# Eight shuffle transfers a head pair, a rebuilt end, and half-height queries and projections in a cross-attention kernel

**Profiler page.** One profiled execution on the slowest core, in us unless ns is written; L12 is line 12 of the kernel. 1 busy time (PEld: TensorE's weight loads), 2 busy tenths in 40 slices (PEclk: granted clock), 3 DMA queues, 4 the chain that ended last, 5 costly groups with the idle time before them and its releaser, 6 DMA issues.

```text
span 138.9 us, 2576 instructions
## 1 busy us (share of the span) xinstructions
PE 128.3 (92%) x910; PEld 90.8 (65%) x910; DVE 105.8 (76%) x159; ACT 75.7 (55%) x192; POOL 85.7 (62%) x126
## 2 busy tenths in 40 slices
PE   7999799999789699999999998999997979999992
PEld 7877587559558467766666565667664666676771
DVE  0396754999997845996997899499799759996092
ACT  4143661966758543755838548693992393453110
POOL 7508939799989857196786957839495243005140
PEclk9999999999999999999999999999999999999999
DMA  4999949999999899688889999989996991000004
GB/s 93 249 310 214 110 89 247 256 164 221 240 246 231 197 238 225 169 183 218 204 237 257 237 237 291 233 242 253 237 241 183 251 256 34 5 0 0 0 0 151
DMA packets 25356, 25.87 MB, mean 186 GB/s; under 512 B 16864, under 2 KB 20576, under 8 KB 25344
## 3 DMA queue, kind: packets, MB, share of 16 engines
q1 hardware_dynamic: 22976, 21.93, 67.0%
q0 software_dynamic: 1456, 2.77, 8.8%
q10 hardware_dynamic: 912, 1.02, 2.4%
HBM read 10.50 MB, written 0.52 MB: 79 GB/s over the span
## 4 chain that ended last, share of the span: by engine, by line
PE 56%; SPq 13%; DVE 12%; DMA 6%; ACT 6%; ACTq 3%; issue 2%
SPq L276 13%; PE ctxb L986 10%; PE score L970 9%; DMA spread<-turned 6%; DVE neg_max L653 6%; PE proj L996 6%; DVE turned L669 5%; PE ctxb L941 4%; PE score L1124 4%; ACT probs L450 4%; PE score L813 3%; ACTq L276 3%; PE foldb L906 3%; PE foldb L921 2%; PE score L1150 1%
## 5 line engine op out<-in xcount | busy, mean ns | idle before, releaser
L388 POOL TENSOR_SCALAR probs<-probs,row_inv 128x512 f32<-128x512 f32 x64 | 44.0, 738 | 27.2 <-DVE row_inv L659 27.2
L450 ACT ACTIVATE probs<-score,neg_max 128x512 f32<-128x512 f32 x64 | 43.3, 687 | 31.6 <-DVE neg_max L653 26.9
L653 DVE TENSOR_REDUCE neg_max<-score 128x2 f32<-128x1024 f32 x32 | 37.6, 1216 | 13.1 <-PE score L970 13.1
L970 PE MATMUL score<-k_t,q_t 64*128 64x256 f32 x256 | 32.7, 391 | 1.4 <-ACT probs L450 1.3
L669 DVE STREAM_TRANSPOSE turned<-probs 128x1024 f32<-128x1024 f32 x28 | 33.0, 1217 | 0.0
L970 PEld LDWEIGHTS score<-k_t,q_t 64*128 64x128 f32 x256 | 23.2, 186 | 8.7 <-ACT probs L450 3.3
L380 POOL DMA_DIRECT2D wo<-in_L_xattn_Wo_dram x32 | 28.1, 1020 | 0.0
L986 PE MATMUL ctxb<-spread,kv 128*64 128x256 f32 x192 | 22.0, 382 | 2.7 <-DMA spread<-turned 2.7
L986 PEld LDWEIGHTS ctxb<-spread,kv 128*64 128x64 f32 x192 | 13.3, 137 | 10.9 <-DMA spread<-turned 4.6
L941 PE MATMUL ctxb<-hq_t,m 128*128 128x512 f32 x28 | 13.7, 611 | 0.0
L450 ACT ACTIVATION_READ_ACCUMULATOR probs<-score,neg_max 128x1 f32 x64 | 13.0, 203 | 0.0
(11 more groups left out here) (144 smaller groups left out, 147.2 us busy)
## 6 DMA issues: line engine op xcount, KB each, us to landing
spread<-turned SPq DMA_DIRECT2D x107, 128.0 KB, 3.6
wo<-in_L_xattn_Wo_dram POOLq DMA_DIRECT2D x32, 64.0 KB, 4.4
wq<-in_L_xattn_Wq_dram SPq DMA_DIRECT2D x1, 1280.0 KB, 12.1
bulk<-in_L_ffn_pweight_dram SPq DMA_DIRECT2D x2, 512.0 KB, 5.3
bulk<-in_L_ffn_nweight_dram SPq DMA_DIRECT2D x2, 512.0 KB, 5.9
bulk<-in_L_xattn_w_kc_q_dram SPq DMA_DIRECT2D x4, 192.0 KB, 8.2
spread<-turned ACTq DMA_DIRECT2D x5, 128.0 KB, 4.0
wq<-in_L_xattn_Wq_dram SPq DMA_DIRECT2D x1, 512.0 KB, 8.4
```

The source lines that it names most:

```text
L388: pool.tensor_scalar(p, p, row_inv[:, j:j + 1], 1.0, ALU.mult, ALU.mult).then_inc(norm_made, 1)
L450: act.activation(probs[:, j, :], score[u % 2][:, h, :], ACT.Exp, bias=neg_max[:, j:j + 1], accum_out=row_sum[:, j:j + 1]).then_inc(exp_mad ...
L653: dve.tensor_reduce(neg_max[:, j:j + 2], score[u % 2][:], axis=AX, op=ALU.max, negate=True)\
L970: product = pe.matmul(score[u % 2][:, h, half * S:half * S + S], q_t[rows, i % 2, b, tt * P:tt * P + P], k_t[rows, b, half * S:half * S + ...
```

**Old kernel.**

| what | value |
|---|---|
| time, median of 3 (lowest to highest) | 139.96 us (138.22 to 140.7) |
| the profiled execution: its time, its span | 140.7 us, 138.9 us |
| TensorE busy | 128.3 us, 92% |
| VectorE busy | 105.8 us, 76% |
| GpSimd busy | 85.7 us, 62% |
| ScalarE busy | 75.7 us, 55% |
| chain that ended last | PE 56%, SP issuing transfers 13%, DVE 12%, DMA 6%, ACT 6%, ACT issuing transfers 3% |
| shuffle transfers issued by SP / by ACT | 107, 3.6 us to landing / 5, 4.0 us |
| loads of `wo` by GpSimd | 32 issues of 64 KB, 1020 ns each |

**Task.**

```python
x = x + attention(layernorm(x), ctx)
x = x + ffn(layernorm(x))
# attention, for each head h
scores = einsum('bhsr,bhlr->bhsl', q_r, k_r)
attn = softmax(scores, axis=-1)
ctx_c = einsum('bhsl,bld->bhsd', attn, kv_rope)
out = einsum('bhsd,hkd->bshk', ctx_c, w_kc_kv).reshape(b, s, H * K) @ Wo.T
# ffn
soft = sigmoid(pweight) - sigmoid(nweight)
weight = einsum('oin,n->oi', soft, exps * mask) * scale[0]
bias = bit_ste(einsum('on,n->o', pbias - nbias, bexps), 4) * biasscale[0]
```

**Patch.** A pair's shuffle is eight transfers of 256 KB instead of sixteen of 128 KB: for each half of the pair (one batch, four of eight tiles) and each source group of 32 partitions, one transfer writes all 128 partitions. A half is sent once its tiles are turned, and the context product of a batch waits only for its half. The loads of `wo` are 16 of 128 KB instead of 32 of 64 KB, at other times. In the last pair the first batch is turned and shuffled too; only four tiles are transposed by TensorE, and for them a copy of `kv` with another order of rows is made by four transfers. ScalarE issues no shuffle transfers. The small scale and bias work and the difference of the two tanh weights go from VectorE to GpSimd. For pairs 3 to 6 the queries of pair i + 1 and projections of pair i - 3 are made as products of 64 rows, one on the upper and one on the lower half of the array, into different banks. The order of the end is new.

```diff
-    return 16 * 16 * (i // 2 + 1)
+    return G * 16 * (i // 2 + 1)
...
-            def spread_probs(i):
-                sp.wait_ge(probs_turned, SLOTS * (i + 1))
-                if i >= 2:
+            def spread_probs(i, half):
+                tiles = slice(4 * half, 4 * half + 4)
+                sp.wait_ge(probs_turned, SLOTS * i + 2 * half + 2)
+                if i >= 2 and half == 0:
                     sp.wait_ge(long_made, contexts_count(i))
-                for g, k in BLOCKS[SHARED if i == SECOND else 0:]:
-                    spread_block(sp, i, g, k)
+                for g in range(G):
+                    sp.dma_start(spread[i % 2][:, g, tiles, :, :].rearrange("p j l r -> p (j l r)"),
+                                 turned[i % 2][g * BK:g * BK + BK, :, tiles, :, :].rearrange("c k j l r -> c k (j l r)"))\
+                      .then_inc(probs_spread[i % 2][half], 16)
 
 
             load_wk(sp, 0)
@@ -311,12 +308,19 @@
             load_wk(sp, 3)
             sp.dma_start(wkv[:], wkv_dram).then_inc(ld_wkv, 16)
             for i in range(LASTP):
-                spread_probs(i)
+                for half in range(2):
+                    spread_probs(i, half)
+                if i == 0:
+                    for b in range(B):
+                        sp.wait_ge(kv_made[b], 1)
+                    for k in range(G):
+                        sp.dma_start(kv_turned[k * BK:k * BK + BK, :, :], kv[k:P:G, :, 0:DC]).then_inc(kv_moved, 16)
...
+            spread_probs(LASTP, 0)
...
-            def load_wo(p, j):
-                pool.dma_start(wo[j * BK:j * BK + BK, p, :, :, :], wo_dram[j, :, :, 2 * p:2 * p + 2, :])\
-                    .then_inc(ld_wo[p], 16)
+            def load_wo(p, h):
+                pool.dma_start(wo[:, p, h, :, :], wo_dram[:, :, :, 2 * p + h, :]).then_inc(ld_wo[p], 16)
...
+            def ffn_scales():
+                pool.wait_ge(mask_made, 1)
+                pool.wait_ge(ld_small, 16 * 7)
+                link(pool.tensor_scalar(bits[:, 3, :], mask_t[:], 0.5, 0.5, ALU.mult, ALU.add))
+                link(pool.tensor_tensor(bits[:, 3, :], bits[:, 3, :], bits[:, 0, :], ALU.mult))
+                pool.tensor_scalar(bits[:, 3, :], bits[:, 3, :], scales[:, 0:1], 0.5, ALU.mult, ALU.mult)\
+                    .then_inc(scales_made, 1)
...
+            def ffn_difference(ot):
+                pool.wait_ge(tanh_made, 2 * ot + 2)
+                pool.tensor_tensor(pw[:, ot, :], pw[:, ot, :], nw[:, ot, :], ALU.subtract).then_inc(difference_made, 1)
...
-                    for j in range(K // BK):
-                        if i == 0:
-                            load_wo(half, j)
-                        elif i < LASTP and j // 2 == half:
-                            load_wo(i + 1, j)
+                    if i == 0:
+                        for h in range(2):
+                            load_wo(half, h)
+                    elif i == 2:
+                        for p in (3, 4):
+                            load_wo(p, half)
+                    elif i < SECOND:
+                        load_wo(2 if i == 1 else i + 2, half)
+                    if i == 5 and half == 1:
+                        ffn_scales()
+                    elif i == SECOND:
+                        ffn_difference(half)
...
+            def take_split_queries(p):
+                act.wait_ge(long_made, queries_count(p - 1))
+                act.activation(q_t[:, p % 2, 1, :], fold_bank[:, 0:S], ACT.Copy)
+                act.activation(q_t[:, p % 2, 0, :], ctx_bank[:, 0:S], ACT.Copy).then_inc(long_taken, 1)
...
-            act.wait_ge(probs_turned, SLOTS * LASTP)
-            act.wait_ge(long_made, contexts_count(SECOND))
-            for g, k in BLOCKS[:SHARED]:
-                spread_block(act, SECOND, g, k)
             exponentials(u + 2)
...
+            take_late_contexts(SECOND, 0, 1)
+            take_late_contexts(SECOND, 1, 2)
+            for j in range(TT * 2, TILES):
+                take_transposed(j)
+            take_late_contexts(LASTP, 0, 3)
             act.wait_ge(ffn_w_transposed, 1)
             act.activation(w_ffn_t.rearrange("p t d -> p (t d)"), ffn_w_bank, ACT.Copy)\
                .then_inc(ffn_w_taken, 1)
-            take_hidden(0)
-            take_hidden(1)
             take_late_contexts(LASTP, 1, 4)
-            take_hidden(2)
-            take_hidden(3)
+            for t in range(T):
+                take_hidden(t)
...
-            ffn_difference(0)
+            turn_two(v, 0)
             inverses(v + 1)
-            ffn_scales()
+            turn_two(v, 1)
             ffn_weights(0)
-            ffn_difference(1)
-            ffn_weights(1)
 
...
+            def half_height(bank, stationary, moving, start, stop):
+                return pe.matmul(bank, stationary, moving, start=start, stop=stop, skip_group_check=True)
+            def queries_and_projections(i):
+                p, old = i + 1, i - 3
+                upper, lower = slice(0, 64), slice(64, P)
+                query_bank = [ctx_bank[:, 0:S], fold_bank[:, 0:S]]
+                def query_part(rows, t, b, start):
+                    return half_height(query_bank[b], m[rows, p, t, :], hq_t[rows, t, b, :], start, t == DT - 1 and not start)
+                def projection_part(rows, b, tt, start):
+                    return half_height(out_bank[b][:, tt * D:tt * D + D], ctx_t[rows, (TT * b + tt) * P:(TT * b + tt) * P + P],
+                                       n_all[rows, old, :], start and tt == 0, False)
+                pe.wait_ge(long_taken, contexts_count(i - 1))
+                pe.wait_ge(fold_taken, values_count(i - 1))
+                for t in range(DT):
+                    query_part(upper, t, 0, t == 0)
+                    last = query_part(lower, t, 1, t == 0)
+                last.then_inc(query_half, 1)
+                for tt in range(TT):
+                    projection_part(upper, 0, tt, old == 0)
+                    last = projection_part(lower, 1, tt, old == 0)
+                last.then_inc(projection_half, 1)
+                pe.wait_ge(query_half, old + 1)
+                for t in range(DT):
+                    query_part(upper, t, 1, False)
+                    last = query_part(lower, t, 0, False)
+                last.then_inc(long_made, 1)
+                pe.wait_ge(projection_half, old + 1)
+                for tt in range(TT):
+                    projection_part(upper, 1, tt, False)
+                    last = projection_part(lower, 0, tt, False)
...
+                        if (i, b) != (LASTP, 1):
+                            rows, columns = kv[:, b * LT + lt, h * DC:h * DC + DC], spread_columns(i, b, h, lt)
+                        else:
+                            rows, columns = kv_turned[:, b * LT + lt, :], probs_t[:, lt, h * S:h * S + S]
...
-            transpose_probs(0)
-            transpose_probs(1)
-            transpose_probs(2)
-            projections(LASTP - 2)
-            transpose_probs(3)
-            pe.wait_ge(probs_taken, 1)
             values_side(LASTP)
-            late_contexts(SECOND, 0)
-            transpose_probs(4)
-            transpose_probs(5)
-            late_contexts(LASTP, 0)
-            transpose_probs(6)
-            transpose_probs(7)
-            pe.wait_ge(probs_taken, 7)
+            pe.wait_ge(exp_made, TILES * LASTP + 6)
             pe.wait_ge(bias_made, 1)
             for ot in range(DT):
                 last = pe.matmul(bias_bank[:, ot * P:ot * P + P], b_col[:, ot:ot + 1].broadcast_to([P, P]),
                                  ident[:], start=True, stop=True)
             last.then_inc(bias_spread, 1)
-            late_project_tile(0, 0)
-            late_project_tile(0, 1)
+            projections(LASTP - 2)
+            late_contexts(SECOND, 0)
             late_contexts(SECOND, 1)
-            pe.wait_ge(probs_taken, TILES)
+            for j in range(TT * 2, TILES):
+                transpose_probs(j)
+            late_project(SECOND, 0)
+            late_project(SECOND, 1)
+            late_contexts(LASTP, 0)
+            pe.wait_ge(probs_taken, 3)
             pe.wait_ge(ffn_w_made, DT)
             for it in range(DT):
                 for ot in range(DT):
                     last = pe.transpose(ffn_w_bank[:, it * D + ot * P:it * D + ot * P + P],
                                         w_ffn[:, ot, it * P:it * P + P], ident[:])
             last.then_inc(ffn_w_transposed, 1)
+            late_contexts(LASTP, 1)
+            late_project(LASTP, 0)
+            late_project(LASTP, 1)
             transpose_hidden(0)
             transpose_hidden(1)
-            late_contexts(LASTP, 1)
             ffn(0)
-            late_project_tile(1, 0)
-            late_project_tile(1, 1)
+            transpose_hidden(2)
             ffn(1)
-            transpose_hidden(2)
             transpose_hidden(3)
             ffn(2)
             ffn(3)
```

(103 more changed lines are left out.)

42 lines of the change are left out of this document (8 added, 34 removed).

**Predicted.** The prediction took TensorE to bound the kernel while pairs 3 to 6 are scored, with most to win at the end. Its terms, 0.5 + 1.6 + 2.4 - 1.0 - 0.5 = 3.0 us, gave 136.9 us, range 134.3 to 139.9.

**Effect.** Run time went up by 25.6%.

The kernel after the change takes 176.12 us (173.56 to 180.22, 12 executions) against 140.37 us (138.22 to 143.27, 12 executions) before. The ratio is 1.256, with a 95% interval of 1.248 to 1.264: slower by a quarter, 35.8 us between the medians.

The account below looks back on a forecast made before the run.

Parts of the forecast that it names:

- a chance of 0.08 for slower: Whole kernel: 0.08 for slower by over 2%, beside 0.55 for faster by over 2% and 0.37 for within 2%.
- TensorE to be the bound while pairs 3 to 6 are scored: Scoring of pairs 3 to 6: TensorE's products in the chain follow each other without a gap.
- the added transfers near the end: Near the end: 1 MB more at 231 GB/s, about 4.5 us, landing before TensorE finishes pair 6's contexts and transposes.
- strongest way to the other side: At the end: delayed normalising and finely cut transfers make TensorE wait some 2.5 us for shuffles; time stays 139.5 us.
- fewer and earlier shuffle transfers bring little in the middle: Scoring of pairs 3 to 6: shuffle transfers bring little, as TensorE's products in the chain run without a gap.
- The half-height products, counted at 0.5 us: Pairs 3 to 6: starts after a set of another height win 0.1 to 0.2 us a pair, 0.5 us for four.
- The end, counted at 1.6 + 2.4 - 1.0 us: End: 1.6 us idle time and 2.4 us for four transposed tiles go; later last-layer small products cost 1.0 us.
- the 0.95 us wait for the shuffle of pair 5: From 106 to 113 us: TensorE's wait for that shuffle goes, within the 1.6 us of idle time counted.
- GpSimd's added work, counted at 0.5 us: Just ahead of pair 6's normalising: scale work moved to GpSimd may hold the normalising up by some 0.5 us.
- the sum of 3.0 us: Whole kernel: total gain forecast, 0.5 + 1.6 + 2.4 - 1.0 - 0.5 = 3.0 us.

**Why the prediction was wrong.**

The prediction was 136.9 us, with a range of 134.3 to 139.9 and a chance of 0.08 for slower. The measured time is 176.12 us.

**The main cause, which the sum had no term for.** The change also reshapes the loads of `Wo`: 16 transfers of 128 KB to all 128 partitions in place of 32 of 64 KB to 32 partitions. Their source is walked with four column blocks outermost. With these loads alone put back, the kernel after takes 133.07 us; with these loads alone put into the kernel before, it takes 174.6 us, beside 141.4. So the loads account for the whole loss, and for the gain of the rest that it hides.

**What in this form is slow.** It is the size of the outermost dimension of the source. With 16 in place of 4 there, and the same 128 partitions, 1,024 pieces of 128 bytes and 128 KB, the kernel after took 133.26 us. With 4 in place of 256 there, in loads of 32 KB to 32 partitions, the kernel before went from 142.55 to 167.58 us; part of that may be GpSimd's longer issuing, but TensorE's wait for shuffles rose from 1.6 to 16.2 us. With 4 outermost, four or fewer packets of `Wo` are in flight for 97% of the time the loads take (in the kernel before 62%). That fits a load carried by four of the sixteen transfer engines; which engine a packet ran on was not recorded. The Trainium skill says this on the page "DMA: Bandwidth & Descriptors", section "Why a DMA increments its semaphore by 16 and not by 1": the transfer uses the largest number of engines up to 16 that divides the slowest dimension of both sides. By that rule, 128 and 4, or 32 and 4, give four engines, 128 and 16, or 32 and 256, sixteen; the eight kernels measured here, three of the first kind and five of the second, agree, in their times and in their packets in flight.

**How it reaches the end.** With `Wo` loads in flight a shuffle transfer of 256 KB landed after 8.1 us at 133 GB/s in all (from 112 to 120 us), without them after 4.7 us at 235 GB/s (from 134 to 153 us). The issuing of one took 1.6 us in the middle, with the old loads put back 1.1 us. TensorE waited 23.6 us for shuffles, before 2.7 us. After five of the seven waits its granted clock was at the lower level, 1.2 GHz: sixteen records of the context product took 3.68 us (once 3.37) in place of 1.95, and these products were busy for 9.5 us more (31.5 against 22.0). The two together are 20.9 + 9.5 = 30.4 of some 36 us; another part lies ahead of the first shuffles, where TensorE waited 3.8 us for a weight whose load had been late. That all of it follows from the `Wo` loads is shown by the run with them put back.

What slows the shuffle's packets is not shown. Two things come together in all three slow kernels. `Wo` moves through few packets at a time, and 1,536 packets of 128 bytes appear that no other kernel has. In the kernel after these took 315 us of engine time, more than twice the 143 us of the packets that carry `Wo`. No run has one of the two without the other.

**The step that failed.** The prediction has no term for the reshaped loads: it put them at nothing, without a reason, and they cost 43 us (176.12 against 133.07). It could do so because it took TensorE to be the bound while pairs 3 to 6 are scored, its products in the chain following each other without a gap, so that nothing the transfers did there would show. In the kernel after TensorE waited in that very stretch, up to 6.0 us at a time. The chain of the kernel before also gave a warning. It has no gap in the pieces that the prediction read, where pair 6 is scored, but one pair earlier it passes through 9.8 us of issuing (the first and the last of its issues are shown) and a landing of 3.9 us before the context product (start and length in us, then the engine and what it did):

```profile
69.93 0.51 SPq L276
...
79.14 0.59 SPq L276
...
79.78 3.94 DMA spread<-turned
...
83.77 3.67 PE ctxb L986 x32
```

TensorE waited 0.6 us for that shuffle. So that shuffle of the kernel before was already late by a little, and the engines that carried them were 94 to 102% busy in the stretches of 12 us from 64 to 88 us: there was no room for loads that slow them.

**What held, at the end.** The prediction took the added transfers near the end to go on at the 231 GB/s of the kernel before. They did: 235 GB/s from 134 to 153 us, and TensorE waited 0.4 us for the late shuffles. The last `Wo` load had been issued at 115.5 us. The prediction's strongest way to the other side, more finely cut shuffle transfers and GpSimd's added work, gave 139.5 us; with the old loads put back both stand in the kernel that takes 133.07 us, so neither did harm. It did not look at the loads.

**The idea that fewer and earlier shuffle transfers bring little in the middle.** In the trace of the change with the old loads, the scores of the last pair begin at 96.4 us in place of 99.8. Of these 3.4 us some 1.6 were gained before pair 3 is scored, 1.1 of them a shuffle wait that is gone. In pairs 3 to 6, of which the prediction spoke, 1.8 us were gained: 0.6 for a shuffle wait and the rest for the half-height products. So it was right that the shuffle had little to give in these pairs; the sum left out what it gave ahead of them.

**The half-height products, counted at 0.5 us.** The direction was right and the size too small: taking them back gave 134.36 us in place of 133.07, so 1.3 us. The mechanism is the one named: the set after a set of the same height starts sooner (1.73 us in place of 1.93 for the second scores).

**The end, counted at 1.6 + 2.4 - 1.0 us.** Right in kind, and too small both ways. The last piece of the last projection, before in the chain and with the old loads in the timeline:

```profile
131.82 0.86 PE score L996 x4
```

```profile
122.61 0.59 PE L1013 MATMUL score<-n_all,q_t 128*128 128x256 f32 x2
```

It ends at 132.7 us before and at 123.2 us in the change with the old loads. From the first scores of the last pair to there it is 26.8 us in place of 32.9, a gain of 6.1 us where 4.0 were counted; the 0.95 us wait for the shuffle of pair 5 is among what went. The tail after it takes 8.0 us in place of 6.2, a loss of 1.8 us where 1.0 was counted.

**GpSimd's added work, counted at 0.5 us.** It did no harm that can be seen. In the kernel after the twelve small operations took about 3.3 us and each difference 2.4 us, and with the old loads GpSimd is not on the chain anywhere between 70 and 122 us.

In all, the change without its new loads is worth 5.1% (ratio 0.949, 0.932 to 0.965), some 7 us, and the sum of 3.0 us was less than half of it. The loads' form took that and 36 us more.

**What to carry to other kernels.**

Before merging transfers, write down the outermost dimension of both sides as the instruction will carry it: with 4 there on one side, loads of 2 MB in all cost this kernel 43 us, with 16 there nothing that could be told from noise. Where the transfer engines are some 90% busy, as here, a load that nobody waits for can still decide the time, through the transfers that are waited for. Follow the chain back through more than one stage before calling an engine the bound. And when a change has several parts, price each line that touches a transfer, however small it is in bytes: here 2 MB of 27 decided the time.

**What the runs showed of the hardware that was not expected.**

- The same 128 KB in 1,024 pieces took GpSimd 2,115 ns to issue with 4 outermost and 898 ns with 16 outermost.
- With 4 outermost, the software queue shows 1,536 packets of 128 bytes in all that the other forms do not have (packets under 512 B: 18,400 in the kernel after, 16,864 with 16 outermost). They are three to one to the 512 packets of 4 KB that carry `Wo`, and in the kernel after at most twelve of them were in flight at once. They took 205 ns each in the mean, a 4 KB packet of `Wo` 278 ns. What they are for was not found.
- A shuffle transfer that reads 32 partitions and writes 128 in packets of 2 KB is not slower than the old one of 4 KB packets between 32 and 32 partitions: in stretches of 12 us all transfers together moved up to 270 GB/s with the new ones (old loads, 52 to 64 us) and up to 254 GB/s in the kernel before. The two kernels differ in more than the shuffle, so this bounds its cost and does not measure it.
- After a wait for the shuffle TensorE's granted clock was at the lower level in five cases of seven; after a wait of 3.54 us it stayed at the upper one, after a wait of 3.27 us it did not.
